# Early word gathers, position and segment sums on TensorE, zero products in its gaps, and expert weights loaded in halves

**Profile.** One profiled execution on the slowest core, in us unless ns is written; L12 is line 12 of the kernel. 1 busy time (PEld: TensorE's weight loads), 2 busy tenths in 40 slices (PEclk: granted clock), 3 DMA queues, 4 the chain that ended last, 5 costly groups with the idle time before them and its releaser, 6 DMA issues.

```text
span 289.8 us, 5855 instructions
## 1 busy us (share of the span) xinstructions
PE 215.7 (74%) x1402; PEld 154.5 (53%) x1402; DVE 209.6 (72%) x717; ACT 128.7 (44%) x263; POOL 132.2 (46%) x127
## 2 busy tenths in 40 slices
PE   0406397599999999999987841079999999999100
PEld 0204152346564647474625541069899999999100
DVE  1075565839889999996956457948788888888494
ACT  1002348367969787878676120023334343333000
POOL 2618765542746876150614536103454455445400
PEclk9999879989999999999999575569999999999755
DMA  6842516998323422020201103533344444542698
GB/s 225 236 98 36 71 19 158 359 322 289 43 34 38 103 42 76 1 75 0 74 11 64 55 36 134 142 93 111 109 129 142 122 128 125 143 122 79 226 349 306
DMA packets 30024, 35.69 MB, mean 123 GB/s; under 512 B 3876, under 2 KB 27689, under 8 KB 29740
## 3 DMA queue, kind: packets, MB, share of 16 engines
q1 hardware_dynamic: 18556, 19.48, 21.9%
q0 software_dynamic: 7440, 12.10, 17.5%
q10 hardware_dynamic: 4000, 3.77, 4.1%
HBM read 22.84 MB, written 13.42 MB: 125 GB/s over the span
## 4 chain that ended last, share of the span: by engine, by line
PE 61%; DMA 13%; issue 10%; POOL 7%; DVE 6%; ACT 1%; SPq 1%; DVEq 0%; POOLq 0%; ACTq 0%
PE ps L464 6%; PE ps L640 6%; PE ps L611 6%; PE ps L465 6%; PE ps L466 6%; PE ps L535 5%; PE ps L518 5%; PE ps L520 4%; POOL h L378 4%; PE ps L474 4%; PE ps L705 3%; DMA w_lo<-w 3%; PE ps L552 3%; PE ps L726 2%; DVE h L1312 2%
## 5 line engine op out<-in xcount | busy, mean ns | idle before, releaser
L446 POOL DMA_INDIRECT y_rows<-yd,to_row x39 | 38.4, 984 | 50.9 <-DVE yd L1305 46.9
L427 POOL DMA_INDIRECT x_rows<-rows,dest x32 | 31.6, 986 | 35.4 <-DVE dest L1163 27.8
L783 ACT ACTIVATE prob<-ps,rn 128x512 f32<-128x512 f32 x64 | 38.6, 685 | 9.0 <-PE ps L520 9.0
L770 ACT ACTIVATE xT_hi<-ps 128x256 fp32r<-128x256 f32 x39 | 15.0, 384 | 45.0 <-PE ps L705 44.4
L378 POOL DMA_INDIRECT h<-w_word,widx x16 | 25.2, 1575 | 9.1 <-DMA h<-w_pos 5.3
L640 PE MATMUL ps<-wq,xT 128*128 128x384 f32 x64 | 26.1, 558 | 3.8 <-ACT xT L770 3.8
L400 POOL TENSOR_TENSOR rstd<-var_e,half 128x2 f32<-128x2 f32 x16 | 13.3, 828 | 28.9 <-DVE var_e L974 28.9
L464 PE MATMUL ps<-w_hi,xT_hi 128*128 x78 | 26.0, 333 | 0.4 <-DVE xT_lo L1264 0.4
L1264 DVE TENSOR_TENSOR xT_lo<-ps,xT_hi 128x256 fp32r<-128x256 f32 x39 | 16.5, 424 | 13.3 <-ACT xT_hi L770 13.1
L705 PE MATMUL ps<-cf,qst 128*128 128x128 f32 x78 | 16.2, 291 | 12.8 <-DMA qst<-x_rows 12.8
L464 PE MATMUL ps<-w_hi,yT_hi 128*128 x78 | 25.2, 323 | 0.2
(11 more groups left out here) (134 smaller groups left out, 544.6 us busy)
## 6 DMA issues: line engine op xcount, KB each, us to landing
qst<-x_rows SPq DMA_DIRECT2D x39, 129.0 KB, 2.3
w_lo<-w SPq DMA_DIRECT2D x4, 1024.0 KB, 10.6
biases<-b SPq DMA_DIRECT2D x2, 1024.0 KB, 13.8
prob<-y_rows SPq DMA_DIRECT2D x4, 512.0 KB, 5.6
later<-y_rows SPq DMA_DIRECT2D x8, 256.0 KB, 7.2
out<-h ACTq DMA_DIRECT2D x8, 256.0 KB, 3.7
h<-w_pos SPq DMA_DIRECT2D x3, 512.0 KB, 11.0
x_rows<-pad_rows SPq DMA_DIRECT2D x1, 903.0 KB, 16.3
```

What stands on the lines that cost most here:

```text
L427: nc.gpsimd.indirect_dma_start(out=x_rows, out_offset=bass.IndirectOffsetOnAxis(ap=dest[:, t, k:k + 1], axis=0), in_=rows[:, t % (2 * RBUF ...
L446: nc.gpsimd.indirect_dma_start(out=y_rows, out_offset=bass.IndirectOffsetOnAxis(ap=to_row[:, t:t + 1], axis=0), in_=slot_y[:, n, :], in_of ...
L783: nc.scalar.activation(prob[:, a, g, :], bank(S_BANK + g), ACT.Exp, scale=rn[:, p % 2, c:c + 1]).then_inc(probs_ready[a], 1)
```

**Starting point.**

| what | value |
|---|---|
| median of three executions | 292.4 us (292.37 to 294.1) |
| profiled execution, its own time | 291.65 us |
| its span in the profile | 289.8 us |
| TensorE busy | 215.7 us, 74% of the span |
| VectorE, ScalarE, GpSimd busy | 209.6, 128.7, 132.2 us |
| TensorE busy from 46 to 58 us, from 58 to 147 us | 7.32 of 12 us, 89 of 89 us |
| DMA from 46 to 58 us, from 58 to 67 us | 302 GB/s, 330 GB/s |
| transfer of the word ids | issued at 0.71 us, 2.4 us from issue to landing |

**Computes.**

```python
emb = W_word[src] + W_pos[:seq_len][None, :, :] + W_seg[seg]
mu = jnp.mean(emb, axis=-1, keepdims=True)
var = jnp.mean(jnp.square(emb - mu), axis=-1, keepdims=True)
h = (emb - mu) * jax.lax.rsqrt(var + LN_EPS) * gamma + beta
...
q = q / (jnp.linalg.norm(q, axis=-1, keepdims=True) + EPS)
...
h = h + attention(_layernorm(h), Wq, Wkv, Wproj)
...
scores = xf @ W_gate + b_gate
topk_val, topk_idx = jax.lax.top_k(scores, TOP_K)
h_e = jax.nn.relu(jnp.einsum('nd,edh->neh', xf, W1) + b1)
y = jnp.einsum('neh,ehd->ned', h_e, W2) + b2
...
h = h + jnp.einsum('ned,ne->nd', y, w)
```

**Change tried.**

`FIRST` becomes 3. The words of the first six sequences are gathered straight into `h` as soon as the word ids are there, without positions under them (the gather writes and does not add). TensorE forms position plus segment rows for those six sequences with two products each, the identity times the position table and the one-hot times the segment table, and VectorE adds the sum to the words. The positions of the other ten sequences are loaded when the first four words have landed. TensorE multiplies a tile of zeros into an unused bank: two products before the position sums, two after them, five after the first pair's query/key/value projection and two after its key transposes. The halves of w1 and w2 are issued at four separate points, two of them when words of pairs 2 and 3 have landed, and the biases behind the segments of pair 5.

```diff
-SEGS, FIRST = 3, 2
+SEGS, FIRST = 3, 3
...
-POS = [(0, 2), (2, 4), (4, 8), (8, 12), (12, SEQS)]
+POS = [(2 * FIRST, 8), (8, 12), (12, SEQS)]
...
+        blank = sb("blank", [P, 512])
...
-        seg_ids, seg_one_hot, seg_table = qT[0:SEGS, 0, :].bitcast(I32), qT[0:SEGS, 1, :], y[0:SEGS, 0, :]
+        early = 2 * FIRST * P
+        seg_ids, seg_one_hot = prob_f[0:SEGS, 0:early].bitcast(I32), prob_f[0:SEGS, early:2 * early]
+        seg_table, pos_rows = y[0:SEGS, 0, :], h[:, SEQS - 1, :]
...
-        S_BANK, QKV_BANK, SEG_BANK = 0, 4, 2
+        S_BANK, QKV_BANK, SEG_BANK, ZERO_BANK = 0, 4, (2, 3, 6), 1
...
-            positions(0)
+            sp.dma_start(pos_rows, w_pos).then_inc(pos_rows_in, 16)
             sp.dma_start(seg_ids, seg_rows.partition_broadcast(SEGS)).then_inc(seg_rows_in, 16)
             sp.dma_start(seg_table, w_seg).then_inc(seg_rows_in, 16)
-            positions(1)
             sp.dma_start(sidx[:], seg_idx).then_inc(seg_ids_in, 16)
             sp.dma_start(gam[:], gamma.partition_broadcast(P)).then_inc(norms_in, 16)
             sp.dma_start(bet[:], beta.partition_broadcast(P)).then_inc(norms_in, 16)
-            for n in range(2, len(POS)):
+            for t in range(2 * FIRST - 2):
+                sp.wait_ge(words_added[t], 16)
+            for n in range(len(POS)):
+                if POS[n][1] == SEQS:
+                    sp.wait_ge(seg_product, FIRST)
                 positions(n)
 
-            sp.wait_ge(segments_added[7], 16)
-            for dst, src, done in ((w1_lo, w1, w1_in), (w2_lo, w2, w2_in)):
+            for dst, src, done, landed in ((w1_lo, w1, w1_in, (words_added[5], words_added[7])),
+                                           (w2_lo, w2, w2_in, (segments_added[7], segments_added[9]))):
                 for k in range(KC):
+                    sp.wait_ge(landed[k], 16)
                     sp.dma_start(dst[:, k, :].bitcast(F32).rearrange("p (e d) -> p e d", e=EXPERTS),
                                  src.rearrange("e (k p) d -> k p e d", p=P)[k]).then_inc(done, 16)
+            sp.wait_ge(segments_added[11], 16)
             sp.dma_start(b1_f, b1.rearrange("e d -> (e d)").partition_broadcast(P)).then_inc(biases_in, 16)
...
+            def early_words(t):
+
+                pool.wait_ge(word_ids_in, 16)
+                gather(t, w_word, widx, words_added[t], ALU.bypass)
...
-            for i in range(-3, PAIRS + 4):
+            for t in range(2 * FIRST - 2):
+                early_words(t)
+            embedding_power(0)
+            early_words(2 * FIRST - 2)
+            attention_power(0)
+            early_words(2 * FIRST - 1)
+            for i in range(PAIRS + 4):
                 if live(i + 1):
                     embedding_power(i + 1)
-                if 2 <= i + 2 < PAIRS:
+                if FIRST <= i + 2 < PAIRS:
                     segments(i + 2)
...
-                    last = nc.tensor.matmul(ps[:, SEG_BANK + p, a * D:(a + 1) * D], seg_one_hot[:, t * P:(t + 1) * P],
-                                            seg_table, start=True, stop=True)
+                    o = ps[:, SEG_BANK[p], a * D:(a + 1) * D]
+                    nc.tensor.matmul(o, ident, pos_rows, start=True, stop=False)
+                    last = nc.tensor.matmul(o, seg_one_hot[:, t * P:(t + 1) * P], seg_table, start=False, stop=True)
                 last.then_inc(seg_product, 1)
 
 
+            def zeros(count):
+
+                for n in range(count):
+                    nc.tensor.matmul(bank(ZERO_BANK), blank[:, 0:P], blank[:], start=True, stop=True)
+
+            pe.wait_ge(blank_ready, 1)
+            zeros(2)
+            pe.wait_ge(pos_rows_in, 16)
+            pe.wait_ge(table_in, 16)
             pe.wait_ge(seg_rows_in, 32)
             pe.wait_ge(seg_picked, 1)
             for p in range(FIRST):
                 segment_rows(p)
+            zeros(2)
             for i in range(-1, PAIRS + 3):
...
                     queries_keys_values(i + 1)
+                if i == -1:
+                    zeros(5)
...
                     k_transposes(i + 1)
+                if i == -1:
+                    zeros(2)
...
+            V.memset(blank[:], 0.0).then_inc(blank_ready, 1)
             V.memset(half[:], -0.5).then_inc(half_ready, 1)
...
                     attention_statistics(i + 1)
+                if 0 <= i + 2 < FIRST:
+                    add_segments(i + 2)
                 if live(i):
                     squared_norms(i)
...
-                if 0 <= i + 2 < 2:
-                    add_segments(i + 2)
```

More of the change, by code:

```diff
@@ L193, in attention_moe_program @@
         word_ids_in, seg_ids_in, seg_rows_in = sem("word_ids_in"), sem("seg_ids_in"), sem("seg_rows_in")
+        pos_rows_in = sem("pos_rows_in")
         seg_picked, seg_product, segments_summed = sem("seg_picked"), sem("seg_product"), sem("segments_summed")
@@ L198, in attention_moe_program @@
         words_added, segments_added = sems("words_added", SEQS), sems("segments_added", SEQS)
-        half_ready, vz_ready, filled = sem("half_ready"), sem("vz_ready"), sem("filled")
+        half_ready, vz_ready, filled, blank_ready = sem("half_ready"), sem("vz_ready"), sem("filled"), sem("blank_ready")
         expert_weights_high, expert_weights_cut = sem("expert_weights_high"), sem("expert_weights_cut")
@@ L376, in _, with gather @@
         def _(pool):
-            def gather(t, table, idx, done):
+            def gather(t, table, idx, done, op=ALU.add):
                 nc.gpsimd.indirect_dma_start(
@@ L380, in gather @@
                     in_offset=bass.IndirectOffsetOnAxis(ap=idx[:, t:t + 1], axis=0),
-                    compute_op=ALU.add).then_inc(done, 16)
+                    compute_op=op).then_inc(done, 16)
+            def early_words(t):
+                pool.wait_ge(word_ids_in, 16)
+                gather(t, w_word, widx, words_added[t], ALU.bypass)
             def words(p):
@@ L981, in add_segments @@
                 dve.wait_ge(seg_product, p + 1)
-                V.tensor_tensor(x, x, ps[:, SEG_BANK + p, :].rearrange("p (a d) -> p a d", a=2),
+                V.tensor_tensor(x, x, ps[:, SEG_BANK[p], :].rearrange("p (a d) -> p a d", a=2),
                                 ALU.add).then_inc(segments_summed, 1)
```

**Estimate beforehand.** The prediction took a chain of latencies, not busy engines, to bound the kernel where the change acts, with TensorE gapless only from about 58 us. Three terms together take 12 us off that path: 280.5 us, range 275.5 to 286.5.

**Outcome.** Run time went down by 3.1%.

| | before | after |
|---|---|---|
| median of all executions | 292.38 us (four) | 283.62 us (281.74 to 283.95, four) |
| ratio to before, 95% interval | | 0.9691 (0.9647 to 0.9734) |
| span in the profile | 289.8 us | 282.0 us |
| first sum on VectorE, start | 16.19 us | 11.60 us |
| attention input of pair 0 on ScalarE, end | 23.27 us | 18.71 us |

What follows compares the result with a forecast made beforehand.

Steps and rivals of the forecast that it cites:

- third term: Turn of pair 1: with w1 started a turn earlier, ScalarE's 4.86 us wait for expert weights falls away, about 4.5 us.
- way to the other side: Weight halves beside pair 3's gathers: two delays give back up to 19 us, about 296 us; slower by over 1%: 0.05.
- first term: Start of pair 0: gathers need only the ids, first sum at 10 to 11 us, about 5.5 us gained.
- second term: Clock at the start: first projection stays mostly slow, only transposes and scores behind it halve, about 2 us.

**Why the prediction was partly right.**

**Main cause.** The kernel got faster, from 292.4 to 283.6 us, chiefly because w1, the expert weights of the first product, now lands before ScalarE asks for it. Before, ScalarE waited 4.86 us for it in the turn of pair 1 (from the query transposes of pair 1 to those of pair 2), TensorE stood idle behind that for 3.04 us and then ran the next projection in 4.44 us, which takes 2.75 now. That turn fell from 18.48 to 13.57 us, which is 4.9 of the 8.1 us gained by the turn of pair 2. With only the weights' waits changed in the kernel before, the turn took 13.59 us and the time fell by 2.1% (1.5% to 2.8%). With the whole change but the old wait of the weights the turn grew to 21.74 us, the wait to 6.84 us, and the time fell by 0.6% only. In the traces the two parts don't simply add: an earlier start asks for the weights earlier, and pays only if they come earlier too. The timed ratios alone (2.1% and 0.6% against 3.1%) are too wide to show this.

**The third term, the weights' wait (4.5 us forecast), was right.** It measured 4.9 us. The forecast took the projection's high-level duration, 2.58 us, from a piece of the chain, which counts from start to start; the timeline gives 2.75 us, and the term hardly changes. The forecast's way to the other side, weight halves that hold up the gathers of pair 3, did not occur: the weight transfers landed in 5.2 to 6.6 us each and no wait for a gather entered the turn of pair 1.

**The first term, 5.5 us from earlier words, is the step that failed.** The prediction put the first sum at 10 to 11 us and let the whole lead through. The words came in time: the transfers that wait for the first four were issued at 10.59 us. But the position and segment sums that replace the position transfers of the first six sequences are work on TensorE that the prediction priced at nothing. They are twelve products in 24 instructions, 13.8 us from 6.82 to 20.6 us. The first VectorE sum already waited for them and came at 11.60, 4.6 us earlier than before. The attention input of pair 0 was then ready at 18.71, also 4.6 us earlier, but its transposes stand in the same queue behind the sums of all three pairs and behind two zero products that held it for 3.6 us more, and started at 24.17, 0.8 us later than before. With the sums of the third pair moved behind the first projection, in place of five zero products, the transposes started 5.1 us and the turns of pairs 1 and 2 5.0 us earlier than with the whole change, and the time fell by 4.4% instead of 3.1%. That shows the queue as the holder of the missing microseconds: the turn of pair 1 then starts 8.1 us before that of the kernel before (0.5 of it an earlier start of the sums in that execution), where 7.5 were forecast for the first two terms together. The Trainium skill, page "TensorE: Matmul & The Clock Gate", section "What happens when you issue a matmul", says that matmuls stay in program order and only weight loads are pulled ahead. The trace agrees: in the whole change 5.5 us lie between the input's end at 18.71 and the transposes' start.

**The second term, about 2 us from the clock with the first projection staying slow, was wrong in its parts and in its net.** The projection did run at the high level (2.82 instead of 5.19 us), because zero products also stand ahead of it; the prediction counted only those behind it. But the two ahead hold the queue for 3.6 us, and the seven behind press the query transposes 0.9 us past their input (33.68 to 34.63 us). Without any zeros the transposes started 3.8 us earlier, the projection took 5.18 us, and the time was the same (ratio 0.9686, 0.9642 to 0.9731, against 0.9691). So the clock term gave nothing that the intervals can tell from zero. That kernel also shows what the start is worth without any help from the clock: 2.9 us both at the first transposes (20.41 against 23.33 us) and at the turn of pair 1 (47.04 against 49.96), where 5.5 were forecast.

**The sum.** 12 us were forecast off the path and 8.1 us came off by the turn of pair 2: the weights' 4.9 and the start's 3.15. The start's share is less than half of the 7.5 us forecast for the first two terms. The measured time lies 3.1 us above the likeliest value, and in the forecast range because that allowed 6 us above it: the third term carries most of the gain, and the miss in the other two, 4.35 us, was smaller than that. So the width of the range covered the failed step; the first two terms do not bear the number out.

**What to carry to other kernels.**

Work that takes the place of a transfer must be priced on the engine that now does it, at the clock that engine has at that moment, and looked for in that engine's queue: what stands behind it waits even when its input is ready. When a start is moved forward, look at the next thing that the earlier work will ask for; here an earlier start without earlier weights only lengthened the wait for them. Filler that raises a clock should stand where the queue has nothing to do, and its own duration belongs in the sum.

**What the runs showed of the hardware.**

TensorE's clock did not rise during the position and segment sums, though the engine was busy for 13.84 of 13.86 us and the profile's granted clock reads 1.00 in that stretch. An identity product there took 1.19 to 1.22 us for its two instructions, and in the kernel with the third pair's sums later the same product took 0.59 to 0.70 us behind the projection. Here the durations tell the level, 1.2 GHz in the first case and 2.4 in the second, and the granted clock, before its first fall, doesn't: in the kernel without zeros a group of four transposes of one line and shape took 1.11 us at 20.41 us, where the granted clock reads 1.00, 1.06 us at 34.42, where it reads 0.50, and 0.60 us at 48.40, where it reads 1.00 again. In the three kernels with zeros the level rose at the end of the two zero products behind the sums or just after them (transposes 0.80, 0.84 and 1.06 us, then the projection 2.82 us in all three), and without zeros the projection right behind the sums still ran at the low level (5.18 us). The Trainium skill, page "TensorE: Matmul & The Clock Gate", section "The HAM clock gate", says that the slow clock is the default and that activity releases the fast one. The rise at the zeros agrees with that, but in the kernel without zeros the sums held TensorE for 13.8 us (6.64 to 20.41) and no rise followed, which does not fit the plain rule. What in the sums differs was not tried.

A word gather that writes took GpSimd 0.95 to 1.22 us in the six cases of the changed kernel, where one that adds took 1.54 us or more in all sixteen of the kernel before. Issued one after the other, the first four started 1.25 to 1.42 us apart instead of 1.85 to 2.01.
